# Graph attention and product-key attention in one kernel: diagonals moved behind the exponentials, and a rearranged prologue

## The diff under test

In an early slot the sixteen diagonals of the unit two ahead are made right behind the exponentials, where they stood behind the last copies and the weights of the slot; the square roots for a block's norms follow them, ahead of the early masks. In the prologue x is loaded and normalized in two parts (12 and 14 tiles), and TensorE's transposes and products are ordered to match. ScalarE empties the first banks alone, and computes the exponential factors ahead of the copy of the column sum. ScalarE also rounds the first two bf16 parts, from two buffers, with block 0's masks in between; VectorE subtracts, and its last subtraction writes the third part itself. Block 0's 13 pairs of masks have a place of their own and are used by both of its passes, so they are loaded and made once.

```diff
     def masks_done(v):
-        return (steps_done(v) + 1) // 2
+        return mask_no((steps_done(v) + 1) // 2)      # mask_no(q): q if q < PAIRS else q - PAIRS
...
-        scaled = big[:, 0:T // 2 * GH * HX].rearrange("p (t h n) -> p t h n", t=T // 2, h=GH)
+        SC = T // 2 * GH * HX
+        scaled = [big[:, o_pk + k * SC:o_pk + (k + 1) * SC].rearrange("p (t h n) -> p t h n", t=T // 2, h=GH) for k in range(2)]
+        first_masks = big[:, 0:PAIRS * 2 * W2].bitcast(BF16).rearrange("p (b k m n) -> p b k m n", b=PAIRS, k=2, m=2)
+        def mask_pair(n, k):
+            return first_masks[:, n, k, :, :] if n < PAIRS else masks[:, n % RM, k, :, :]
...
+        parts = [(g + k, part) for g in (0, 2) for part in range(2) for k in range(2)]
...
+        T1 = 12
+        order = ([("x", c) for c in range(T1 // 4)] + [("h", c) for c in range(T1 // HT)]
+                 + [("x", c) for c in range(T1 // 4, CH)] + [("h", c) for c in range(T1 // HT, HF)])
...
         def by_dve(f):
-            return f % 2 == 1 and not F_WC <= f < F_END
+            return f % 2 == 1 and not F_WC <= f < F_END and f >= F_WC - 9
...
-            sp.dma_start(xres[:], x).then_inc(x_in, 16)
+            for k, (t0, t1) in enumerate(((0, T1), (T1, T))):
+                sp.dma_start(xres[:, t0:t1, :], x[:, t0:t1, :]).then_inc(x_in[k], 16)
...
 # ScalarE
+            empty(0, F_WC - 9)
+            act.wait_ge(var_ready, 2)
+            nc.scalar.activation(stat[:, 2, T1:T], stat[:, 1, T1:T], ACT.Sqrt, bias=eps[:], scale=1.0 / P).then_inc(std_ready, 1)
+            empty(F_WC - 9, F_HS)
             act.wait_ge(offs_ready, 1)
             nc.scalar.activation(v_fac[:, 0, :, :], d_off[:], ACT.Exp).then_inc(fac_ready, 1)
...
+            empty(F_HS, F_END)
...
                     nc.scalar.activation(prob[:, c * 512:c * 512 + w], prob[:, c * 512:c * 512 + w], ACT.Exp,
                                          bias=nmax[:], accum_out=rpart[:, c:c + 1]).then_inc(exp_done, 1)
+                if diag_for is not None and not diag_for.late:
+                    diagonals(diag_for)
+                for b, k in roots:
+                    block_root(b, k)
                 if early_masks is not None:
                     mask_pairs(*early_masks)
...
                 if ahead is not None:
                     weights(ahead)
-                if diag_for is not None and not diag_for.late:
-                    diagonals(diag_for)
                 if late_masks is not None:
                     mask_pairs(*late_masks)
...
-                mask_pairs(0, 2 * PAIRS)
+                for i, (g, part) in enumerate(parts):
+                    half, k = divmod(g, 2)
+                    act.wait_ge(scaled_ready, i + 1)
+                    nc.scalar.copy(split_sb[:, half * (T // 2):(half + 1) * (T // 2), :, k, part, :], scaled[g % 2]).then_inc(part_ready, 1)
+                    if i % 2:
+                        mask_pairs(2 * (i // 2), 2 * (i // 2) + 2)
+                mask_pairs(8, PAIRS)
...
 # VectorE
-            norm(xn, xres[:], sq, 1).then_inc(xn_ready, 1)
+            less_mean(0, 0, T1)
+            variance(0, T1)
+            less_mean(1, T1, T)
+            scaled_rows(0, 0, T1)
+            variance(T1, T)
+            scaled_rows(1, T1, T)
...
+                def begin(g):
+                    half, k = divmod(g, 2)
+                    t0, buf = half * n, scaled[g % 2]
+                    fac = v_fac[:, k, t0:t0 + n, :]
+                    if g >= 2:
+                        after(done[g - 2])
+                    mark(nc.vector.tensor_tensor(buf[:, :, :, 0:HD], h_ext[:, t0:t0 + n, 0:P].rearrange("p t (h n) -> p t h n", h=GH),
                                                  fac.unsqueeze(3).to_broadcast([P, n, GH, HD]), ALU.mult))
+                    after(mark(nc.vector.tensor_copy(buf[:, :, :, HD:HX].rearrange("p t h o -> p t (h o)"), fac)))
+                    dve.sem_inc(scaled_ready, 1)
+                def rest_of(g, part):
+                    half, k = divmod(g, 2)
+                    t0, buf = half * n, scaled[g % 2]
+                    dve.wait_ge(part_ready, parts.index((g, part - 1)) + 1)
+                    cut = split_sb[:, t0:t0 + n, :, k, part - 1, :]
+                    if part == 1:
+                        after(mark(nc.vector.tensor_tensor(buf, buf, cut, ALU.subtract)))
+                        dve.sem_inc(scaled_ready, 1)
+                    else:
+                        done[g] = mark(nc.vector.tensor_tensor(split_sb[:, t0:t0 + n, :, k, 2, :], buf, cut, ALU.subtract))
+                for g in (0, 2):
+                    begin(g)
+                    begin(g + 1)
+                    rest_of(g, 1)
+                    rest_of(g + 1, 1)
+                    rest_of(g, 2)
+                    rest_of(g + 1, 2)
```

More of the change, by code:

```diff
@@ L154, in steps_done, with mask_no @@
         return 2 * T if v < 0 else slot_end[min(v, GSLOTS - 1)]
+    def mask_no(q):
+        return q if q < PAIRS else q - PAIRS
     def masks_done(v):
-        return (steps_done(v) + 1) // 2
+        return mask_no((steps_done(v) + 1) // 2)
     def pass_before(v):
@@ L296, in build @@
         assert o_w + 2 * P + 2 * GH <= o_graph
-        scaled = big[:, 0:T // 2 * GH * HX].rearrange("p (t h n) -> p t h n", t=T // 2, h=GH)
+        SC = T // 2 * GH * HX
+        scaled = [big[:, o_pk + k * SC:o_pk + (k + 1) * SC].rearrange("p (t h n) -> p t h n", t=T // 2, h=GH) for k in range(2)]
+        assert 2 * SC <= 2 * NH * (P + NK) and PAIRS * 2 * W2 <= o_h
+        first_masks = big[:, 0:PAIRS * 2 * W2].bitcast(BF16).rearrange("p (b k m n) -> p b k m n", b=PAIRS, k=2, m=2)
+        def mask_pair(n, k):
+            return first_masks[:, n, k, :, :] if n < PAIRS else masks[:, n % RM, k, :, :]
         hit_flat = hit[:, :, :].rearrange("p k n -> p (k n)")
@@ L332, in value_tile @@
             return v_late[:, (t - TA) * P:(t - TA + 1) * P]
-        x_in = sem("x_in")
+        x_in = [sem("x_in0"), sem("x_in1")]
         w_in = sem("w_in")
@@ L358, in build @@
         wide_ready = sem("wide_ready")
+        scaled_ready = sem("scaled_ready")
+        part_ready = sem("part_ready")
         split_ready = sem("split_ready")
@@ L432, in build @@
         HF = (T + HT - 1) // HT
-        F_XT, F_H = 0, CH
+        T1 = 12
+        order = ([("x", c) for c in range(T1 // 4)] + [("h", c) for c in range(T1 // HT)]
+                 + [("x", c) for c in range(T1 // 4, CH)] + [("h", c) for c in range(T1 // HT, HF)])
         F_WC = CH + HF
+        assert order[F_WC - 9] == ("x", T1 // 4)
         F_HS = F_WC + 2 * NH // 4
@@ L448, in prologue_fill @@
         def prologue_fill(f):
-            if f < F_H:
-                c = f
-                return xT[:, c * 512:c * 512 + chunk(c)], chunk(c)
             if f < F_WC:
-                c = f - F_H
+                kind, c = order[f]
+                if kind == "x":
+                    return xT[:, c * 512:c * 512 + chunk(c)], chunk(c)
                 n = min(HT, T - HT * c)
@@ L480, in load_pair @@
                 p, i = divmod(q, PAIRS)
+                p += p > 0
                 if q >= RA:
@@ L582, in _ @@
             pe.matmul(ps[:, 7, P:P + 2 * GH], wT, a_sb, start=True, stop=True).then_inc(wa_ps, 1)
-            pe.wait_ge(xn_ready, 1)
             pe.wait_ge(wa_ready, 1)
-            for c in range(CH):
-                f = F_XT + c
-                room(f)
[L589 to L599, removed]
+            for f in range(F_WC):
+                kind, c = order[f]
+                if order[f] == ("x", 0):
+                    pe.wait_ge(xn_ready, 1)
+                if order[f] == ("x", T1 // 4):
+                    pe.wait_ge(xn_ready, 2)
+                if kind == "h" and order[f - 1][0] == "x":
+                    need_emptied(pe, f)
+                room(f)
+                if kind == "x":
+                    for j in range(chunk(c) // P):
+                        mm = pe.transpose(ps[:, f % 8, j * P:(j + 1) * P], xn[:, 4 * c + j, :], ident[:])
+                else:
+                    for j in range(min(HT, T - HT * c)):
+                        t = HT * c + j
+                        mm = pe.matmul(ps[:, f % 8, j * HE:(j + 1) * HE], xT[:, t * P:(t + 1) * P], w_ext[:], start=True, stop=True)
                 mm.then_inc(filled, 1)
@@ L639, in graph_step @@
                     mm = pe.matmul(ps[:, B_G[nt], 0:2 * HC].rearrange("p (h k n) -> p h k n", h=2, k=2)[:, :, 1, :],
-                                   masks[:, q % RM, 0, m % 2, nt * P:(nt + 1) * P],
+                                   mask_pair(mask_no(q), 0)[:, m % 2, nt * P:(nt + 1) * P],
                                    split_sb[:, m, 2 * hp:2 * hp + 2, 1, :, :].rearrange("p h s n -> p h (s n)"),
@@ L868, in _, with empty @@
             act.wait_ge(var_ready, 1)
[L869 to L874, removed]
+            nc.scalar.activation(stat[:, 2, 0:T1], stat[:, 1, 0:T1], ACT.Sqrt, bias=eps[:], scale=1.0 / P).then_inc(std_ready, 1)
```

(72 more changed lines are left out.)

## The computation

```python
# x: (3327, 128), adj: (3327, 3327), 0 or 1, about 1 in 400 set, with the diagonal
def gnn(x, adj, W, a, gamma, beta):             # 4 heads of 32
    h = (x @ W).reshape(n, heads, head_dim)
    src = jnp.einsum('nhd,d->nh', h, a[:head_dim, 0])
    dst = jnp.einsum('nhd,d->nh', h, a[head_dim:, 0])
    e = leaky(src[:, :, None] + dst.T[None, :, :])          # leaky: e > 0 ? e : 0.2 e
    attn = softmax(where(adj > 0, e, NEG_INF), axis=-1)
    return layernorm(einsum('nhm,mhd->nhd', attn, h)) * gamma + beta

def ffn(x, Wq_pk, pk_keys, Wq, keys_table, values_table, Wo):   # 8 heads of 128
    q = (x @ Wq) * DIM ** -0.5
    kv_scores, ind = product_keys(x, Wq_pk, pk_keys)     # best 16 of 128*128 rows for each token and head
    k = einsum('bnhk,bnhkd->bnhd', kv_scores, keys_table[ind])
    v = einsum('bnhk,bnhkd->bnhd', kv_scores, values_table[ind])
    attn = softmax(causal(q @ k.T), axis=-1)
    return (attn @ v) @ Wo

x = x + gnn(layernorm(x), adj, ...)
x = x + ffn(layernorm(x), ...)
```

## Where the time went without the edit

| | before |
|---|---|
| median of 3 runs | 4544.86 us |
| profiled execution, its own time | 4543.68 us |
| its span | 4541.9 us |
| granted TensorE clock, mean | 0.947 |
| TensorE busy | 3919.0 us (86%) |
| VectorE busy | 3517.7 us (77%) |
| ScalarE busy | 2319.1 us (51%) |
| GpSimd busy | 3165.1 us (70%) |
| GpSimd gathers, whole span | 3328, busy 3159.8 us, idle before them 1283.6 us, of it 1019.3 us issue |

### One profiled run, no edit

The page is one execution under the profiler, slowest core; times in us unless marked ns, Lnnn a source line. Parts: engine busy times, 40 slices in busy tenths (PEclk is TensorE's granted clock), DMA queues, the critical chain, the costliest instruction groups (busy, mean ns, idle before and its releaser), DMA issues.

```text
span 4541.9 us, 73946 instructions
## 1 busy us (share of the span) xinstructions
PE 3919.0 (86%) x22455; PEld 3157.5 (70%) x22455; DVE 3517.7 (77%) x12690; ACT 2319.1 (51%) x6477; POOL 3165.1 (70%) x3340
## 2 busy tenths in 40 slices
PE   3477678788888888888899999999999999999998
PEld 3266566666676667677677777777777777777776
DVE  7788878887887888788787777877777777787772
ACT  3366666666666677676533334334343343434333
POOL 0376677777766676676777777777777777777773
PEclk8788888998988899999999999999999999999999
DMA  2355455555555555455443333333333333333332
GB/s 73 89 159 152 146 156 161 168 160 159 166 152 165 152 171 172 150 184 158 147 121 105 120 106 105 120 106 119 106 105 119 105 120 106 106 120 106 106 106 70
DMA packets 281694, 592.29 MB, mean 130 GB/s; under 512 B 60480, under 2 KB 165056, under 8 KB 280000
## 3 DMA queue, kind: packets, MB, share of 16 engines
q0 software_dynamic: 159744, 436.42, 32.5%
q1 hardware_dynamic: 121536, 150.96, 10.6%
HBM read 572.85 MB, written 14.29 MB: 129 GB/s over the span
## 4 chain that ended last, share of the span: by engine, by line
PE 54%; POOL 13%; ACT 12%; DVE 12%; issue 8%; DMA 1%; DVEq 0%; POOLq 0%; ACTq 0%
PE ps L709 24%; POOL big L561 13%; PE ps L746 10%; PE ps L731 8%; ACT big L911 7%; PE ps L637 4%; PE ps L736 3%; DVE big L1135 2%; PE ps L639 2%; DMA big<-adj_cols 1%; PE ps L723 1%; ACT big L973 1%; ACT big L949 1%; PE ps L696 1%; ACT big L898 1%
## 5 line engine op out<-in xcount | busy, mean ns | idle before, releaser
L561 POOL DMA_INDIRECT big<-kv_table,row_no x3328 | 3159.8, 949 | 1283.6 <-issue 1019.3
L709 PE MATMUL ps<-big 128*128 128x256 f32 x6656 | 1606.9, 403 | 275.0 <-ACT big L911 189.6
L709 PEld LDWEIGHTS ps<-big 128*128 128x128 f32 x6656 | 1345.4, 204 | 527.9 <-ACT big L911 219.5
L1377 DVE TENSOR_SCALAR_CACHE_REDUCE big<-ps 128x512 f32<-128x512 f32 x576 | 398.3, 692 | 559.6 <-PE ps L731 553.6
L731 PE MATMUL ps<-big 128*128 128x512 f32 (+3 forms) x1568 | 729.9, 576 | 116.8 <-DVE big L1377 109.7
L962 ACT ACTIVATE big<-big,nmax 128x512 f32<-128x512 f32 (+3 forms) x784 | 520.5, 665 | 605.2 <-DVE nmax L1393 604.9
L746 PE MATMUL ps<-big 128*128 128x128 f32 x5616 | 754.0, 278 | 39.7 <-ACT big L973 36.1
L746 PEld LDWEIGHTS ps<-big 128*128 128x128 f32 x5616 | 683.8, 192 | 70.8 <-ACT big L973 65.0
L973 ACT COPY big<-ps 128x512 f32<-128x512 f32 (+3 forms) x784 | 413.9, 543 | 485.2 <-PE ps L736 483.9
L1135 DVE SCALAR_TENSOR_TENSOR big<-ps,neg_d,big 128x256 bf16<-128x256 f32 x1352 | 543.2, 475 | 81.6 <-ACT big L898 78.9
L731 PEld LDWEIGHTS ps<-big 128*128 128x128 f32 x1568 | 242.9, 193 | 381.1 <-DVE big L1377 372.0
(11 more groups left out here) (150 smaller groups left out, 4178.1 us busy)
## 6 DMA issues: line engine op xcount, KB each, us to landing
big<-adj_cols SPq DMA_DIRECT2D x338, 256.0 KB
big<-kv_table,row_no POOLq DMA_INDIRECT x3328
kv_spill<-big SPq DMA_DIRECT2D x48, 256.0 KB, 4.6
big<-kv_spill SPq DMA_DIRECT2D x8, 1536.0 KB, 7.1
big<-kv_spill SPq DMA_DIRECT2D x8, 1280.0 KB, 6.9
big<-kv_spill SPq DMA_DIRECT2D x8, 1024.0 KB, 5.7
big<-kv_spill SPq DMA_DIRECT2D x8, 768.0 KB, 4.9
big<-kv_spill SPq DMA_DIRECT2D x8, 512.0 KB, 4.3
```

The source lines that it names most:

```text
L561: nc.gpsimd.indirect_dma_start(rows_of(n)[:, k, :], None, kv_table[:, :], bass.IndirectOffsetOnAxis(ap=row_no[:, n.ring, k:k + 1], axis=0) ...
L709: mm = pe.matmul(ps[:, B_KV, 0:256], diag[:, n.d, k, :], rows[:, k, :], start=(k == 0), stop=(k == TOPK - 1))
L1377: nc.vector.tensor_scalar(prob[:, c * 512:c * 512 + w], ps[:, bank, 0:w], SCALE, None, ALU.mult, ALU.max, accum_out=smax[:, c:c + 1]).then ...
```

## Expected

The prediction took GpSimd's gathers as the bound, with its waits for TensorE to free row buffers: 4544.9 - 22 (prologue) - 75 (early slots) - 5 (clock, start waits) = about 4443 us, 8 in 10 between 4412 and 4482.

## Timing with the edit

New time over old: 1.0018, so close to no change.

| | before | changed |
|---|---|---|
| median | 4543.86 us (20 runs) | 4551.93 us (20 runs) |
| lowest to highest | 4538.39 to 4550.13 us | 4547.94 to 4558.78 us |
| span of the profiled execution | 4541.9 us | 4547.5 us |
| granted TensorE clock, mean | 0.947 | 0.944 |

The ratio is 1.0018, with a 95% interval of 1.0012 to 1.0025: 8 us slower, where 4443 us was forecast.

A forecast was written before the change was run, and what follows sets the result against it.

The forecast's parts named there:

- The prologue, forecast at 22 us: Before the early slots: shorter load, norm, split and mask waits let GpSimd start 22 us earlier.
- to the first product of the split: In the prologue: norm in two parts and exponential factors ahead of the column sum save about 9 us.
- from there to the first gate: In the prologue's split: twelve casts leave VectorE, but it now waits for ScalarE; about 7 us saved.
- from there to the combination: In the prologue: block 0's second pass needs no new masks; of 19.2 us of gates waiting, 6 counted as saved.
- The 5 us for a better clock and shorter waits at the start: Whole kernel and its start: a further 5 us taken off the forecast time.
- Most of the 195 us goes from TensorE's path: Early slots, 330 to 1950 us: earlier diagonals remove most of TensorE's 148.0 us diagonal and 46.8 us xT-copy waits.
- a bound of 20 us: Early slots with three chunks or a block to combine: TensorE and VectorE are both near 20 us there.
- GpSimd's limit: Early slots: GpSimd's gathers take 20.1 us a unit; it can give back only its 102.2 us of waiting for TensorE.
- 70 to 80 us: Early slots: the gain counted from GpSimd's 102.2 us of waiting, as TensorE and VectorE are near 20 us in some slots.
- 75 us of gain: Early slots: the figure entered in the forecast sum for the gain counted as 70 to 80 us.
- The other side: Early slots: diagonals delay the key copy, each of 96 slots grows 0.4 us, about 4561 us; chance of slower 0.03.

## Looking back

### Why the prediction was wrong

**The main cause.** In the 32 early slots whose queries have three chunks of keys, ScalarE's sixteen diagonals (4.76 us) used to run while TensorE and VectorE made the logits and the maximum, so they cost next to nothing: TensorE waited 16.1 us for them in all 32. Moved behind the exponentials, they stand between the slot's maximum and ScalarE's copy of the summed keys (the key copy), which TensorE waits for to turn the keys; and TensorE's sum is over before that queue is. Those slots took 753.7 us instead of 701.6. With the old place given back in these slots alone the kernel took 4502.41 us instead of 4551.93, and with half the diagonals of these slots left out, the rest in the new place, 4484.82 us.

**The prologue, forecast at 22 us, was sized about right.** Block 0's combination began 21.2 us earlier (121.07 for 142.27), and the new prologue alone, with the diagonals in their old place, measured 4518.81 us beside 4543.33. By parts: to the first product of the split 7.1 us (45.45 for 52.53) where I counted 9; from there to the first gate 6.9 us where I counted 7 (30.6 us for 37.5); from there to the combination 7.2 us where I counted 6 (45.0 for 52.2), though the gates' wait for masks, from which I took these 6, fell by 11.9 us (19.2 to 7.3). The 5 us for a better clock and shorter waits at the start did not come: the mean granted clock was 0.944, 0.947 before, and the first maximum came 20.2 us earlier, no more than the 21.2 us of the combination.

**"Most of the 195 us goes from TensorE's path" is the step that failed.** I took the 148.0 us that TensorE waited for diagonals, and 46.8 us for the copy queued behind them, as a price that a better place removes, in all early slots alike. The wait for the diagonals did go, to 7.8 us, and came back one step later: 153.2 us for the key copy, 17.9 before. All of the work on ScalarE that stood ahead of the key copy of a slot still stood there, and the diagonals had been the part of it that filled the wait for the maximum. The wait for the copy of a finished block into xT fell only from 46.8 to 33.7 us. I had it queue behind diagonals and masks, but in the code it stands behind the wait for the slot's maximum as well, and in the changed kernel's three-chunk slots ScalarE was idle for 7.1 us ahead of its four copies until that maximum. In the changed kernel ScalarE is idle before the exponentials for 69.5 us in the three-chunk slots, where it was for 9.4.

**The wait was not spread evenly.** In the slots with one chunk of keys (tiles 0 to 3) TensorE had waited 108.9 us for diagonals, in those with two (tiles 4 to 7) 45.4, and in those with three (tiles 8 to 11) 16.1. In the last group there was almost nothing to win, and the wait for the key copy grew most there, by 79.6 us (72.3 in tiles 0 to 3, 39.1 in tiles 4 to 7). A cut of the stretch into its three kinds of slot, in the trace of before, would have shown that. I named these slots only as near a bound of 20 us.

**GpSimd's limit bound in two kinds of slot and not in the third.** I let its 102.2 us of waiting for row buffers cap the gain, and counted 70 to 80 us of it. In tiles 0 to 3 it had waited only 30.3 us for TensorE, so most of TensorE's 108.9 us of waiting for diagonals there cost the kernel nothing; with that wait gone, GpSimd waited 37.1 us and the slots took 5.3 us more. In tiles 4 to 7 its wait fell from 40.9 to 9.3 us and the slots gave 25.3 us, which is most of what could be had. In tiles 8 to 11 it rose from 52.0 to 108.3 us: there it was TensorE that bound. Where 75 us of gain stood in the sum, the time from the first to the last maximum grew by 26.8 us (5.3 - 25.3 + 52.1 = 32.1 in the early slots, less 5.3 that the late ones gave back).

**The other side was named, but priced at 3 in 100.** I gave "the diagonals hold the key copy back" 0.4 us a slot and 4561 us. The mechanism was the right one. That its 38 us lie near the 32.1 us measured in the early slots is luck in part: I had 0.4 us in each of 96 slots, and it was 1.6 us in each of 32, while another 32 got 0.8 us shorter each, and some of it came from the square roots, which I had not priced. The diagonals alone, moved in the kernel before, measured 4557.05 us, 13.7 us slower.

**What I left out altogether.** The square roots went ahead of the key copy too. Eight of the three-chunk slots have one, each with a table load of 1.28 us. With the roots put back alone the kernel took 4533.28 us, 18.7 us less. The parts measured one by one are -24.5 us for the prologue and +13.7 for the diagonals; from their sum of -10.8 to the measured +8.1 it is 18.9 us, about what the roots gave back.

### What to carry to other kernels

Before moving work on an engine, list what stands in its queue between the last thing that it waits for and the next thing that others wait for. Work that is moved across such a wait leaves a time that was free and enters one that may not be; the wait that it causes today vanishes from the profile and may return under another name. And split an average wait by kind of slot first: 148.0 us over 75 slots was 3.4 us a slot in one kind and 0.5 us in another, and choosing the place by the kind of slot (the new one below three chunks of keys, the old one at three) was worth 49.5 us against the new place everywhere.

### What the runs showed of the hardware that I had not expected

Where a wait stands can set which matmuls run slow. TensorE's busy time and granted clock in stretches around one wait of the changed kernel (PE, PEld, DVE, ACT, POOL busy, then the clock, the DMA share and GB/s):

```profile
2129.50:2132.20 2.70, 0.06 (x1) 0.00 (x0) 2.41 (x16) 2.67 (x8) 0.94 (x1) 1.00 0.13 36
2133.00:2136.40 3.40, 3.40 (x22) 3.17 (x21) 3.23 (x10) 0.61 (x2) 2.44 (x3) 0.57 0.44 128
2136.40:2140.50 4.10, 4.10 (x44) 4.08 (x43) 1.34 (x4) 1.07 (x2) 3.19 (x4) 1.00 0.39 114
```

TensorE was idle for 2.67 us up to 2132.23 (its timeline), behind it the granted clock was 0.57 of 2.4 GHz for the next stretch (0.50, the lower level of 1.2 GHz, from 2133 to 2135), and then full again. The Trainium skill describes two levels, with the lower one behind idle time (TensorE: Matmul & The Clock Gate, What's actually happening); the trace agrees. Not every wait had a slow stretch behind it: after 2.35 us of idle time up to 2084.70 in the kernel before, the granted clock stayed at 1.00. So a moved wait can also move the slow matmuls. In tiles 4 to 7 TensorE was idle for about as long before and after the change (696.3 - 570.0 = 126.3 us and 671.0 - 544.9 = 126.1 us), and the whole gain of 25 us is shorter busy time: the sum of rows, now right behind work, took 411 ns a matmul instead of 447. In tiles 8 to 11 the graph's matmuls, now right behind the wait, took 270 ns instead of 248; busy time there rose by 19.0 us (593.5 to 612.5), more than a third of the 52.1 us lost. In the kernel with the old place in those slots they are at 248 ns again.
